# Feed-forward layer: the high half of an activation tile formed behind its own linear part, squares two and two, batch loops written out

### What is the reference?

```python
# a: output of the first attention layer (16, 512, 384); x: the kernel's input; w1 384x1536, w2 1536x384
ff = jax.nn.silu(a @ w1 + b1) @ w2 + b2
r = _rmsnorm(a + ff, alpha2, gamma2)      # v * rsqrt(mean(v * v) + 1e-6) * alpha + gamma
layer_out = _layernorm(x + r)
```

### What does the change do?

In ScalarE's and VectorE's streams, `hid_h` and `hid_l` of tile f follow directly on the product of tile f; before, they stood behind the work of tile f + 1. ScalarE's four squares of the batch before were one block behind tile 3; they now come as two behind tile 2 and two behind tile 3. The batch loops of all five engines' streams, which were loops on the chip, are written out.

```diff
@@ scalar
-            def squares_of(i):
-                for t in range(QT):
+            def squares_of(i, half):
+                for t in (2 * half, 2 * half + 1):
                     act.wait_ge(y_res, i * QT + (t + 1))
                     act.activation(junk[:, t], y[:, t], ACT.Square, accum_out=squares[:, t:t + 1]).then_inc(y_square, 1)
 
             def batch(i, first, last):
-                for f in range(FT + 1):
-                    if f < FT:
-                        n = M3 + f
-                        act.wait_ge(bank_full, i * R + (n + 1))
-                        act.activation(tanh[:, f % 2], ring[:, n % RING], ACT.Tanh, scale=0.5, bias=b1_half[:, f:f + 1])
-                        act.activation(lin[:, f % 2], ring[:, n % RING], ACT.Identity,
-                                       bias=b1[:, f:f + 1]).then_inc(h_lin, 1)
-                    if f:
-                        g = f - 1
-                        act.wait_ge(h_mul, i * FT + (g + 1))
...
-                        act.activation(hid_h[:, g % 3], act_f[:, g % 2], ACT.Copy).then_inc(h_hi, 1)
-                    if f == 3 and not first:
-                        squares_of(i - 1)
+                for f in range(FT):
+                    n = M3 + f
+                    act.wait_ge(bank_full, i * R + (n + 1))
+                    act.activation(tanh[:, f % 2], ring[:, n % RING], ACT.Tanh, scale=0.5, bias=b1_half[:, f:f + 1])
+                    act.activation(lin[:, f % 2], ring[:, n % RING], ACT.Identity,
+                                   bias=b1[:, f:f + 1]).then_inc(h_lin, 1)
+                    act.wait_ge(h_mul, i * FT + (f + 1))
...
+                    act.activation(hid_h[:, f % 3], act_f[:, f % 2], ACT.Copy).then_inc(h_hi, 1)
+                    if f in (2, 3) and not first:
+                        squares_of(i - 1, f - 2)
@@ vector
-                for f in range(FT + 1):
-                    if f < FT:
-                        dve.wait_ge(h_lin, i * FT + (f + 1))
...
-                    if f:
-                        g = f - 1
-                        dve.wait_ge(h_hi, i * FT + (g + 1))
-                        dve.tensor_tensor(out=hid_l[:, g % 3], in0=act_f[:, g % 2], in1=hid_h[:, g % 3],
-                                          op=ALU.subtract).then_inc(h_lo, 1)
-                    if not first and f < FT:
+                for f in range(FT):
+                    dve.wait_ge(h_lin, i * FT + (f + 1))
...
+                    dve.wait_ge(h_hi, i * FT + (f + 1))
+                    dve.tensor_tensor(out=hid_l[:, f % 3], in0=act_f[:, f % 2], in1=hid_h[:, f % 3],
+                                      op=ALU.subtract).then_inc(h_lo, 1)
+                    if not first:
                         finish_part(i - 1, f, second)
@@ the loops; sync, gpsimd, scalar and vector alike
-            with pe.Fori(0, B - 1) as i:
+            for i in range(B - 1):
                 batch(i, False)
```

More of the change, by code:

```diff
@@ L871, in _ @@
             batch(0, True, False)
-            with sp.Fori(1, B - 1) as i:
+            for i in range(1, B - 1):
                 batch(i, False, False)
@@ L895, in _ @@
             add_gamma(0)
-            with pool.Fori(1, B) as i:
+            for i in range(1, B):
                 pow_of(i - 1, 0)
@@ L919, in batch @@
             def batch(i, first, last):
-                for f in range(FT + 1):
-                    if f < FT:
-                        n = M3 + f
-                        act.wait_ge(bank_full, i * R + (n + 1))
-                        act.activation(tanh[:, f % 2], ring[:, n % RING], ACT.Tanh, scale=0.5, bias=b1_half[:, f:f + 1])
-                        act.activation(lin[:, f % 2], ring[:, n % RING], ACT.Identity,
-                                       bias=b1[:, f:f + 1]).then_inc(h_lin, 1)
-                    if f:
-                        g = f - 1
-                        act.wait_ge(h_mul, i * FT + (g + 1))
[L930 to L935, removed]
-                        act.activation(hid_h[:, g % 3], act_f[:, g % 2], ACT.Copy).then_inc(h_hi, 1)
-                    if f == 3 and not first:
-                        squares_of(i - 1)
+                for f in range(FT):
[5 more added lines that the diff above has]
+                    act.wait_ge(h_mul, i * FT + (f + 1))
+                    if f >= 3:
+                        act.wait_ge(down_done, i * (FT - 1) + (f - 2))
+                    elif not first and f < 2:
+                        act.wait_ge(down_done, i * (FT - 1) + (f - 1))
+                    elif not first:
+                        act.wait_ge(sums_full, i * QT)
+                    act.activation(hid_h[:, f % 3], act_f[:, f % 2], ACT.Copy).then_inc(h_hi, 1)
+                    if f in (2, 3) and not first:
+                        squares_of(i - 1, f - 2)
                 if not last:
@@ L946, in _ @@
             batch(0, True, False)
-            with act.Fori(1, B - 1) as i:
+            for i in range(1, B - 1):
                 batch(i, False, False)
             batch(B - 1, False, True)
-            squares_of(B - 1)
+            for half in range(2):
+                squares_of(B - 1, half)
         @block.vector
@@ L1006, in batch @@
             def batch(i, first, second, last):
-                for f in range(FT + 1):
-                    if f < FT:
-                        dve.wait_ge(h_lin, i * FT + (f + 1))
[L1010 to L1013, removed]
-                    if f:
-                        g = f - 1
-                        dve.wait_ge(h_hi, i * FT + (g + 1))
-                        dve.tensor_tensor(out=hid_l[:, g % 3], in0=act_f[:, g % 2], in1=hid_h[:, g % 3],
-                                          op=ALU.subtract).then_inc(h_lo, 1)
-                    if not first and f < FT:
+                for f in range(FT):
+                    dve.wait_ge(h_lin, i * FT + (f + 1))
+                    if f >= 2 or not first:
+                        dve.wait_ge(h_lo, i * FT + (f - 1))
+                    dve.scalar_tensor_tensor(out=act_f[:, f % 2], in0=tanh[:, f % 2], scalar=1.0, in1=lin[:, f % 2],
+                                             op0=ALU.add, op1=ALU.mult).then_inc(h_mul, 1)
+                    dve.wait_ge(h_hi, i * FT + (f + 1))
+                    dve.tensor_tensor(out=hid_l[:, f % 3], in0=act_f[:, f % 2], in1=hid_h[:, f % 3],
+                                      op=ALU.subtract).then_inc(h_lo, 1)
+                    if not first:
                         finish_part(i - 1, f, second)
@@ L1036, in _ @@
             batch(1, False, True, False)
-            with dve.Fori(2, B - 1) as i:
+            for i in range(2, B - 1):
                 batch(i, False, False, False)
```

### What did one profiled run look like?

How to read it: one execution, slowest core, us unless ns; L and a number is a source line. 1 busy time by engine, 2 the same in 40 slices (tenths; PEclk the granted TensorE clock), 3 DMA queues, 4 the chain that set the end, 5 groups by cost and what they waited for, 6 DMA issues and landing times. The chain is left out here.

```text
span 3590.9 us, 71298 instructions
## 1 busy us (share of the span) xinstructions
PE 3363.5 (94%) x23776; PEld 2690.5 (75%) x23776; DVE 2145.5 (60%) x5898; ACT 2174.5 (61%) x5133; POOL 1417.7 (39%) x1818
## 2 busy tenths in 40 slices
PE   7999999999999969999999995999999999999996
PEld 5777777777777658888888884777777777777774
DVE  4655656655556535555555554666666666666665
ACT  4666665666666534444444444777777777777775
POOL 2344334443334410110110112555656555565555
PEclk9999999999999989999999997999999999999998
DMA  3011111121111121111111113011111111111100
GB/s 99 13 59 57 39 39 39 48 68 39 39 39 39 36 104 53 62 52 61 64 50 61 65 41 108 13 40 40 40 40 40 48 57 40 40 51 40 40 19 28
DMA packets 103285, 175.09 MB, mean 49 GB/s; under 512 B 4288, under 2 KB 83392, under 8 KB 102976
## 3 DMA queue, kind: packets, MB, share of 16 engines
q1 hardware_dynamic: 102976, 171.21, 13.9%
HBM read 120.86 MB, written 37.75 MB: 44 GB/s over the span
## 5 line engine op out<-in xcount | busy, mean ns | idle before, releaser
L361 ACT ACTIVATE a_probs<-a_neg_s,a_neg_max 128x512 f32<-128x512 f32 x1280 | 911.6, 716 | 267.5 <-DVE a_neg_max L499 267.5
L499 DVE CUSTOM_DVE_ANT_0 a_neg_s<-a_sc,a_adj 128x512 f32<-128x512 f32 x1280 | 805.9, 685 | 58.3 <-PE a_sc L719 43.6
L370 ACT ACTIVATE a_pt<-a_tp 128x512 f32<-128x512 f32 x960 | 564.3, 588 | 420.1 <-PE a_tp L731 419.8
L731 PE MATMUL a_tp<-a_ident,a_probs 128*128 128x128 f32 x5120 | 726.7, 284 | 89.7 <-ACT a_pt L370 72.7
L731 PEld LDWEIGHTS a_tp<-a_ident,a_probs 128*128 128x128 f32 x5120 | 579.8, 144 | 304.5 <-issue 214.7
L274 POOL TENSOR_SCALAR a_probs<-a_probs,a_row_inv,a_row_keep 128x512 f32<-128x512 f32 x768 | 583.1, 769 | 549.7 <-DVE a_row_inv L512 549.7
L274 POOL TENSOR_SCALAR a_probs<-a_probs,a_row_inv 128x512 f32<-128x512 f32 x512 | 354.2, 711 | 704.1 <-DVE a_row_inv L512 704.1
L743 PE MATMUL a_rb<-a_pt,a_v 128*32 128x256 f32 (+1 forms) x5120 | 452.4, 399 | 2.5 <-ACT a_pt L370 1.5
L924 ACT ACTIVATE ff_tanh<-ff_ring,ff_b_half 128x512 f32<-128x512 f32 x192 | 132.2, 689 | 412.3 <-PE ff_ring L1069 412.2
L526 DVE TENSOR_TENSOR a_ct_l<-a_rb,a_ct_h 128x256 fp32r<-128x256 f32 x224 | 95.2, 425 | 464.2 <-ACT a_ct_h L377 464.2
L743 PEld LDWEIGHTS a_rb<-a_pt,a_v 128*32 128x32 f32 (+1 forms) x5120 | 231.1, 124 | 181.7 <-issue 70.8
(11 more groups left out here) (120 smaller groups left out, 6637.4 us busy)
## 6 DMA issues: line engine op xcount, KB each, us to landing
a_adj<-in_adj_dram SPq DMA_DIRECT2D x32, 1024.0 KB, 8.2
a_x_in<-in_x_dram SPq DMA_DIRECT2D x16, 768.0 KB, 6.3
a_y<-in_x_dram SPq DMA_DIRECT2D x16, 768.0 KB, 4.6
attended_dram<-a_y SPq DMA_DIRECT2D x16, 768.0 KB, 3.5
ff_a_in<-attended_dram SPq DMA_DIRECT2D x16, 768.0 KB, 4.6
ff_a_res<-ff_a_in SPq DMA_DIRECT2D x16, 768.0 KB, 3.5
ff_x_res<-in_x_dram SPq DMA_DIRECT2D x16, 768.0 KB, 4.5
layer_dram<-ff_y SPq DMA_DIRECT2D x16, 768.0 KB, 3.6
```

The lines of the kernel that those rows point to most:

```text
L361: act.activation(probs[:, (4 * n + k) % PR], neg_s[:, (4 * n + k) % NR], ACT.Exp, scale=-1.0, bias=neg_max[:, n % 2, k:k + 1], accum_out=r ...
L370: act.activation(pt[:, m % 2, j, :, (t % 2) * P:(t % 2 + 1) * P], tp[:, k % 2].rearrange("p (c q) -> p c q", c=QT), ACT.Copy).then_inc(ev_ ...
L499: dve.tensor_tensor_reduce(out=neg_s[:, (4 * n + k) % NR], in0=sc[:, k], in1=adj_sb[par][:, t], scale=-L.adj_factor, scalar=3.0e38, op0=AL ...
L731: last = pe.transpose(tp[:, k % 2, c * P:(c + 1) * P], probs[:, (4 * n + k) % PR, c * P:(c + 1) * P], ident[:])
```

### What were the times without the change?

| what | value |
|---|---|
| time, median of 3 runs (lowest to highest) | 3590.14 us (3586.99 to 3592.87) |
| the profiled execution: its time; the span of its trace | 3592.69 us; 3590.9 us |
| busy of the whole span: PE, PEld, DVE, ACT, POOL | 3363.5, 2690.5, 2145.5, 2174.5, 1417.7 us |
| feed-forward matmuls: first `down` starts; last starts | 1300.8; 2154.0 us |
| stretch 1621 to 1728 us (two batches): PE, PEld, DVE, ACT, POOL busy | 104.55, 93.30, 59.78, 49.72, 14.50 us of 107 |
| granted clock of TensorE in that stretch; mean of the run | 1.00; 0.971 |
| instructions in the whole trace | 71298 |

### What was predicted before the run?

TensorE was taken to bound the feed-forward layer; removing 16 waits of 0.73 us and 15 of 0.81 gives 23.9 us, so 3590 less 24 is 3566 us, 8 in 10 between 3559 and 3576.

### Did it help?

Change in run time: -0.7%.

| | before | after |
|---|---|---|
| median (lowest to highest) of 6 runs each | 3589.19 us (3586.22 to 3592.87) | 3564.03 us (3561.53 to 3567.83) |
| ratio to before, 95% interval | | 0.993 [0.9918, 0.9943] |
| span of the profiled execution | 3590.9 us | 3563.2 us |
| instructions in the trace | 71298 | 69865 |
| PE busy, stretch 1320 to 2100 us | 762.79 us | 780.00 us |

The account below looks back on a forecast made before the run.

Parts of the forecast that it names:

- What bounds the layer: Feed-forward layer: TensorE is the bound, busy 104.55 of 107 us in two batches; VectorE 59.78, ScalarE 49.72.
- Where the waits were: TensorE waits for the low half twice per batch: 0.73 us lost before down(10), 0.81 before down(0); both go.
- Why there: hid_h(f) stands behind tanh and linear part of tile f + 1; there only one piece of TensorE's work covers it.
- The longer chain per tile: ScalarE's chain per tile grows to about 2.9 us with the wait for VectorE, below TensorE's 4.2 us.
- The squares: ScalarE's squares in pairs add about 1.4 us twice per batch, absorbed by the lag of two tiles.
- The loops: Written-out batch loops save TensorE nothing, as no gap shows where its loop turns.
- the strongest way to a slower kernel: Fetching instructions of some 13 more batches starves TensorE between matmuls: 2 us per batch, about 3598 us; slower 0.03.
- The sum: TensorE's waits removed: 16 x 0.73 us before down(10) plus 15 x 0.81 before down(0), 23.9 us.
- the first batch's tile 0: The first batch's down(0) also waits for weights, so only 15 waits of 0.81 us were counted there.

### Why was the prediction right?

The measured cause: the new order of the two halves takes away two waits of TensorE per batch, which shortens a batch from 53.77 to 52.03 us, and nothing else in the change moves the time by more than the runs scatter. With the new order alone, loops and squares as before, the kernel took 3563.72 us (ratio 0.9923 [0.9906, 0.994]), as with the whole change (3564.03 us, ratio 0.993 [0.9918, 0.9943]); with the written-out loops alone the ratio was 1.0003 [0.9994, 1.0013].

- *What bounds the layer.* The prediction took TensorE as the bound and looked only at its idle time. That held. In 780 us inside the layer PE was busy for 762.79 before and 780.00 after, at a granted clock of 1.00 in both, and held 3959 matmuls instead of 3837. Matmuls overlap, so a full row does not mean the array at its peak; the weight loads rose from 680.26 to 704.79 us. The Trainium skill says the same ("Perfetto Trace Analysis", section "Identifying the Most-Contended Engine": matmul busy time does not tell how close a kernel is to its limit; the share of peak arithmetic reached and the share of weight loads do). This trace agrees: a 128x384 matmul lasts 0.34 us and the next starts after 0.18, so the row would be full at little more than half that pace, while the weight loads fill 90% of the stretch.
- *Where the waits were.* Read from the timeline: two places per batch, before the second product with w2 of hidden tile 10 and before that of the next batch's tile 0. Both confirmed singly. With tile 0 alone in the new order a batch took 52.87 us instead of 53.77 and the kernel 3574.34 us; with tile 10 alone it took 52.94 and the kernel 3579.53 us. The savings of 0.90 and 0.83 us add up to the 1.73 us of the full order. The waits did not move to another tile.
- *Why there.* TensorE runs two hidden tiles ahead of its second product. The old order made the halves of tile f wait for TensorE's first product, with w1, of tile f + 1. Inside a batch a `down` (the twelve matmuls with w2 for one tile) and an `up` (the nine with w1) lie behind that product on TensorE and cover the 2.6 us that ScalarE and VectorE then need: tanh and linear part of tile f + 1 (0.69 and 0.68 us), VectorE's product of tile f + 1 (0.69 us, with ScalarE's high half of tile f beside it) and the low half of tile f (0.68 us), each beginning shortly before the last has ended. The prediction named only the high half's place in ScalarE's order; on VectorE the low half stood behind tile f + 1 as well. Every run moved both, so what one of them alone would bring is not shown. At the batch's end only one `down` of 2.1 us, at its start only one `up` of 2.1 us does, and TensorE stood for the rest.
- *The longer chain per tile.* ScalarE now waits for VectorE inside each tile, 155.0 us of idle in all. That idle time costs nothing, as TensorE does not wait for it. The prediction gave the chain 2.9 us against TensorE's 4.2 and called it safe; from one tanh to the next it was 2.56 us at tile 0, 3.94 and 3.61 at the two tiles with squares, and the tightest spot of the later batches, the low half of tile 0, had 0.63 us to spare (forecast: 0.6).
- *The squares.* Predicted to be absorbed in pairs at 1.4 us a pair. They are absorbed, and a pair took 1.02 us. The block of four is absorbed too: with the block kept, ScalarE's tile grew to 4.89 us, the next low half was still done 4.15 us ahead of TensorE, and PE was without idle in the same 780 us. The pairing was not needed for the gain.
- *The loops.* Predicted to bring nothing and, as the strongest way to a slower kernel, perhaps to starve TensorE of instructions. Neither came: no step between matmuls over 0.6 us inside the batches, while the larger of the two instruction queues moved 3.16 MB instead of 2.70. The Trainium skill ("Runtime: NRT & Kernel Launch", section "Instruction fetch mechanics") says that a taken branch out of the fetched window stalls an engine until the target is fetched, and that this is one reason why kernels prefer full unrolling where possible. No such stall shows on TensorE here: the loop turns behind the second product of tile 11, and the next matmul follows there in 0.17 us in both forms. Whether a fetch lay there and was hidden by work already queued, the row does not tell.
- *The sum.* The forecast gain was 16 waits of 0.73 us before tile 10's second product and 15 of 0.81 before tile 0's; that makes 23.8 us, for which the prediction wrote 23.9. Between the medians 25.2 were measured. Both terms of the sum were too small. First, a wait costs more than its own step: the matmul after it takes 0.44 us instead of 0.34, and the next one starts 0.27 us later instead of 0.18. With these 0.09 to 0.10 us per wait the period fell by 1.74 us and not by 1.54, and the 31 waits come to about 26.8 us. Second, the first batch's tile 0 was left out with the reason that it waits for weights. The trace before shows otherwise: VectorE's rest of w2 was done at 1297.23 us, the low half at 1300.66, and TensorE started at 1300.79, after a wait of 2.22 us. Behind that wait the twelve matmuls came 0.32 us apart instead of 0.18, at a granted clock of 0.50. With the new order alone the wait was 1.58 us, with the whole change there was none, and in both the clock was 1.00 there and the matmuls came 0.18 us apart. That the wait was none in the one and 1.58 us in the other is chance in part: with the whole change TensorE's first 128x512 matmuls came 0.43 us apart, against 0.23 at full clock, for 5.3 us, and in the kernel before for 3.9 us, so that it reached tile 0 later. That brought another 2.1 us with the order alone and 3.1 with the whole change. How much of it is the shorter wait and how much the clock was not separated.
- *How near the number came.* Measured inside the layer, from its first transposes to its last second product, the profiled executions differ by 29.95 us (with the new order alone by 28.98), 6 us more than the sum. The difference of medians is smaller, 25.2 us with an interval of 20.5 to 29.4, as runs of one kernel scatter by several us: the kernel before took from 3586.57 to 3598.77 us in 16 runs, and the layer began anywhere from 1278.83 to 1283.36 us in the six traces. Beside those 16 runs the order alone gained 28.3 us. The mechanism was right; that the total came within 2 us of the measured one is in part luck.

### What carries over to other kernels?

When the bounding engine waits only at the ends of a software pipeline, read the steps between its instructions around one batch's end: a wait that recurs there tells that a producer stands behind work of the next tile in program order, which the steady state hides. Moving it ahead costs the other engine idle time, which was harmless here with a chain of 2.56 us against the bounding engine's 4.2 per tile; with the squares in one block, one tile of 4.89 us per batch was covered by TensorE's lag of two tiles. Price each such wait by the step it lengthens plus the slower start after it (here 0.09 to 0.10 us), and test places singly: if their savings add up, as 0.90 and 0.83 us did here, the sum per batch is complete. Read the first batch by itself: its wait was longer than the others and was followed by a lower granted clock.

### What did the runs show of the hardware?

- After a wait of 0.57 to 0.66 us, at full granted clock (1.00), the first 128x384 matmul took 0.44 us instead of 0.34 and the one behind it started after 0.27 to 0.29 instead of 0.18 us. Much the same shows behind the twelve transposes, with no wait (0.42 us and 0.26). The two matmuls behind such a wait in the kernel before:

```profile
1719.73 0.44 PE L1080 MATMUL ff_sums<-ff_w_h,ff_hid_h 128*128 128x384 f32 x1 [0.57 <-DVE ff_hid_l L1017]
1720.00 0.34 PE L1081 MATMUL ff_sums<-ff_w_l,ff_hid_h 128*128 128x384 f32 x1
```

- In the first batch, with the old order at tile 0, TensorE's granted clock fell after a wait of 2.02 to 2.22 us (0.50, 0.55 and 0.67 from 1301 to 1304 us in three traces), and the 128x384 matmuls then came 0.32 us apart. With the new order at tile 0 the wait was 1.58, 0.93 or 0 us, the clock was 1.00 in the same stretch and they came 0.18 us apart.
- Some handovers between engines were about 0.08 us shorter with the loops written out. With the new order, VectorE's idle before the low half of tile 0, from the end of its product over ScalarE's 0.63 us copy, was 0.70 us in the kernel after and 0.79 with an on-chip loop; the difference lies before the copy, which began 0.04 us after the product ended and 0.13 us in the loop. It is not so for every tile: in the loop that idle time was 0.78 or 0.79 us at all tiles but tile 1, where it was 0.70 as well. With the old order, TensorE began tile 0's second product 0.14 us after the low half had ended in the loop and 0.06 us after it with the loops written out, which is the step of 1.05 against 0.97 us. The kernel before bears it out by itself: its last batch stands outside the on-chip loop, and there the step is 0.97 us too. What in the loop takes the time is not shown; it costs nothing once TensorE no longer waits.
